# 12 of 40 units' column sums per quad moved from TensorE to GpSimd additions, and one-pass sums of following values

## The chip, the cores and the metric

The kernel runs on one core of one Trainium2 chip. Its time is the device time in microseconds of one execution, as the median of several runs; the profile is one more execution, taken by the hardware profiler.

## What is computed

4096 tokens (2 sequences of 2048) with 512 features pass four layers with a residual each: a convolution with blockwise attention, routed experts, a second attention, and the same experts again. The change touches only the second attention:

```python
x = x + _L0_attn_a_ref(_layernorm(x, axis=-1), ...)
x = x + _L0_ffn_ref(_layernorm(x, axis=-1), ...)
x = x + _L0_attn_b_ref(_layernorm(x, axis=-1), ...)
x = x + _L0_ffn_ref(_layernorm(x, axis=-1), ...)
...
q = (x @ Wq).reshape(B, T, H, Dh)      # H = 16 heads of Dh = 32
k = (x @ Wk).reshape(B, T, H, Dh)
v = (x @ Wv).reshape(B, T, H, Dh)
scores = jnp.einsum('bthd,bshd->bhts', q, k)
mask = jnp.tril(jnp.ones((T, T), dtype=scores.dtype))
scores = scores * mask
attn = jax.nn.softmax(scores / T ** 0.5, axis=-1)
out = jnp.einsum('bhts,bshd->bthd', attn, v).reshape(B, T, H * Dh)
return out @ Wo
```

The mask multiplies: a later key has the score 0, not minus infinity, and still takes part in the softmax. So each query needs the sum of the values that follow it, weighted with one common exponential, and their count.

## The kernel before, in words

Six stages follow each other, each with its own buffers and semaphores: `conv_attention`, `routed_experts`, `project_qkv`, `causal_product_attention`, `project_context`, `routed_experts`. Within a stage the five engines each run their own list of instructions, written out by hand, in order; semaphores are the only link between them.

**Projection (`project_qkv`, L1135).** Eight chunks of 512 tokens, from the last to the first. In a chunk TensorE projects queries, values and keys with three one-pass (f32r) matmuls for each product: both factors are split into a high and a low part (`Split`, `product`, L55). ScalarE copies a high part out of a bank (`highs`), VectorE subtracts it to get the low part (`lows`). Then TensorE transposes the next chunk (`turn_x`) and makes the sums of following values: for each of four tiles of 128 tokens one fp32 matmul of the values with a triangle of ones (`after`, L1318), and one of a running rest with all ones (`ones`, L1319). GpSimd makes the rest: `rest[n + 1] = rest[n] + values[t]` (L1252). VectorE copies the values out of their banks (L1375), ScalarE the sums (L1346). SyncE stores queries, keys (both parts), values and sums in device memory.

**Attention (`causal_product_attention`, L1385).** The 32 pairs of sequence and head are taken four at a time: 8 quads. In a quad the queries come in 4 chunks of 512 (c), and chunk c meets 4c + 4 tiles of 128 keys (j). A pair (c, j) is a unit: 40 units in a quad, chunk 0 has units 0 to 3, chunk 1 units 4 to 11, chunk 2 units 12 to 23, chunk 3 units 24 to 39. The last four units of a chunk lie on the diagonal and are 512, 384, 256 and 128 queries wide, the others 512.

The function `for_quads` (L1554) writes the units of the first quad, a loop over the six middle quads, and the last quad; each engine has a function `at` that says what it does at unit u:

- TensorE (L1958): scores of heads 0 and 1 of unit u into the two banks 4 and 5 in turn (L1913); one peak entry for a later chunk or the next quad (L1878), into banks 0 to 3; then the products with the values for unit u - 2 (`LAG`, L1932) in bank 6, the scores of heads 2 and 3, and the column sums of unit u - 2 (L1943): a matmul of the exponentials with a column block of ones into bank 7. Products and sums are four fp32 matmuls side by side in the array, two records each. Where unit u - 2 has no sums of its own and an entry is due, scores of heads 2 and 3 come ahead of the products (L1967 to L1972); before the change every unit has sums, so this does not occur.
- ScalarE (L2052): the exponential of each score (L2040) into one of five buffers (`exps`, `KEPT`); unit u waits until the buffer of unit u - 5 has been used. At a chunk's end it copies the products and sums out (L2046, L2050), and the transposed ones (L2014, L2016).
- VectorE (L2110): the maximum of each peak entry (L2079), for the softmax; the reciprocals of a chunk's sums at unit end + 5 (`invert_sums`, `LAG + 3`).
- GpSimd (L1838): the mask of the exponentials of each diagonal unit (L1796), the weighting of the later values at the fourth unit of a chunk (L1781, L1786), the addition of that part at the chunk's end + 4 (`add_later`, L1822, L1823), the division at the end + 6 (`normalise`, `LAG + 4`, L1832).
- SyncE: loads for the next quad, the peak row, and the store of a chunk's result.

The first quad differs: its entries are dealt over the units by L1451 to L1458, often two at a time. The last quad has entries for its own chunk 3 only, up to unit 14.

Code for shared sums is in the kernel already: for units in `SHARED`, GpSimd adds the exponentials into one buffer (`add_share`, L1800), their column sums are left out, and at the second diagonal unit of the chunk (`flushes`, L1492) TensorE sums that buffer once (`add_columns(g, c, shared, ...)`, L1954). Before the change `SHARED` is empty.

## Time and profile before

| | |
|---|---|
| median of 3 runs | 2821.03 us (2819.36 to 2827.0) |
| the profiled execution, device time | 2826.23 us |
| its span, first to last instruction | 2824.6 us |
| granted TensorE clock, mean | 0.943 |
| TensorE matmul busy | 2547.2 us, 90% |
| VectorE, ScalarE, GpSimd busy | 1457.0, 1091.5, 690.6 us |
| projection, attention begin at about | 750 us, 1125 us |

Busy times are averages over stages with different limits, so the stretches and single units below say more. PE is TensorE's matmuls, PEld its weight loads, DVE is VectorE, ACT ScalarE, POOL GpSimd, SP SyncE. L1943 is line 1943 of the kernel. A timeline row has the start and the time that it covers; with x8 it merges eight instructions of one kind, and its time reaches from the first start to the last end. Matmuls overlap, so the start of the next kind tells more than the end. In brackets stands the idle time of the engine before the row, and what ended it. PEclk is the share of 2.4 GHz that TensorE was granted.

### The profile page before, as it was taken

To read this page: it belongs to the slowest core of one execution; us is meant where nothing else is said; L and a number is where in the kernel's file an instruction comes from. 1 tells how busy PE (TensorE), PEld (TensorE's weight loads), DVE (VectorE), ACT (ScalarE), POOL (GpSimd) and SP (SyncE) were. 2 spreads that over 40 slices of the span, in tenths; PEclk is the share of its full clock that TensorE was granted. 3 is DMA by queue.
4 is the path that set the end of the run, shared out by engine and by line. 5 is a ranking of instruction groups with operands and counts; after the bars stand their busy time and mean duration, and the time that the engine had idled before them with its cause. 6 is when DMAs were issued, how large, how long until landed. Compare 5 with 4: busy or idle time off the path is not lost. (4 is left out here: it accounts for less than half of the span.)

```text
span 2824.6 us, 42256 instructions
## 1 busy us (share of the span) xinstructions
PE 2547.2 (90%) x15264; PEld 1478.9 (52%) x15264; DVE 1457.0 (52%) x1770; ACT 1091.5 (39%) x2555; POOL 690.6 (24%) x548
## 2 busy tenths in 40 slices
PE   6999998699799999178899999999999999796999
PEld 5777776477577776022233333333333333374777
DVE  4555555567343322256666565666566651144764
ACT  3454544111022121024465555555565556311111
POOL 1334332223034231111131313131312222101321
PEclk9999998799899999568899999999999999898999
DMA  4111200332344444722242424242324220263332
GB/s 118 45 45 45 89 30 30 108 132 91 134 155 170 167 173 155 159 47 55 51 100 61 105 57 103 54 100 66 81 75 87 57 57 16 98 234 130 97 132 74
DMA packets 180901, 267.02 MB, mean 95 GB/s; under 512 B 11408, under 2 KB 67472, under 8 KB 180752
## 3 DMA queue, kind: packets, MB, share of 16 engines
q1 hardware_dynamic: 178576, 256.62, 30.7%
q0 software_dynamic: 2176, 8.39, 0.9%
q8 instruction: 97, 1.59, 0.2%
q14 instruction: 52, 0.43, 0.1%
HBM read 172.43 MB, written 92.27 MB: 94 GB/s over the span
## 5 line engine op out<-in xcount | busy, mean ns | idle before, releaser
L2040 ACT ACTIVATE exps_b<-banks_b 128x512 f32<-128x512 f32 (+3 forms) x1280 | 616.4, 532 | 557.0 <-PE banks_b L1913 553.9
L2079 DVE TENSOR_REDUCE piece_peaks_b<-banks_b 128x4 f32<-128x2048 f32 x192 | 440.3, 2293 | 365.7 <-PE banks_b L1878 365.7
L1913 PE MATMUL banks_b<-queries_b,keys_b 97*128 97x512 f32 (+3 forms) x1280 | 464.9, 437 | 58.9 <-DMA queries_b<-minus_peaks_T_b 32.7
L1913 PEld LDWEIGHTS banks_b<-queries_b,keys_b 97*128 97x128 f32 x1280 | 206.0, 195 | 510.4 <-ACT exps_b L2040 384.6
L1796 POOL TENSOR_TENSOR exps_b<-exps_b,since_b 128x512 f32<-128x512 f32 x128 | 163.7, 1279 | 700.7 <-ACT exps_b L2040 700.7
L1932 PE MATMUL banks_b<-exps_b,values_b 128*32 128x512 f32 (+3 forms) x2560 | 315.7, 567 | 0.4 <-POOL exps_b L1796 0.2
L1943 PE MATMUL banks_b<-exps_b,ones_b 128*32 128x512 f32 (+3 forms) x2560 | 312.0, 561 | 0.0
L1878 PE MATMUL banks_b<-keys_high_b,queries_high_b 32*128 32x512 f32 (+3 forms) x1664 | 158.6, 423 | 57.4 <-DVE piece_peaks_b L2079 20.6
L1878 PEld LDWEIGHTS banks_b<-keys_high_b,queries_high_b 32*128 32x128 f32 x1664 | 73.5, 193 | 156.9 <-issue 77.1
L1008 ACT ACTIVATE xT_high_e<-banks_e 128x512 fp32r<-128x512 f32 x64 | 34.3, 601 | 282.0 <-PE banks_e L202 282.0
L401 POOL TENSOR_TENSOR probs_a<-probs_a,over_sums_a 128x512 f32<-128x512 f32 x64 | 66.0, 1042 | 283.9 <-DVE over_sums_a L729 283.9
L2081 DVE TENSOR_TENSOR scratch_b<-banks_b,upto_b 128x2048 f32<-128x2048 f32 x32 | 73.3, 2292 | 86.7 <-PE banks_b L1878 86.7
L628 ACT ACTIVATE probs_a<-masked_a,minus_peak_a 128x128 f32<-128x128 f32 x256 | 99.0, 394 | 42.0 <-DVE minus_peak_a L724 42.0
L1943 PEld LDWEIGHTS banks_b<-exps_b,ones_b 128*32 128x32 f32 x2560 | 51.6, 110 | 99.8 <-issue 93.7
L57 PE MATMUL banks_e<-up_high_we,hiddenT_high_e 128*128 128x512 f32 x256 | 101.8, 398 | 0.2
L1087 DVE TENSOR_TENSOR hidden_e<-banks_e,gate_e 128x512 f32<-128x512 f32 x64 | 43.8, 690 | 111.3 <-PE banks_e L59 111.3
L59 PE MATMUL banks_e<-up_low_we,hiddenT_high_e 128*128 128x512 f32 x256 | 100.7, 393 | 0.0
L59 PE MATMUL banks_e<-down_low_we,xT_high_e 128*128 128x512 f32 x256 | 100.6, 393 | 0.0
L57 PE MATMUL banks_e<-down_high_we,xT_high_e 128*128 128x512 f32 x256 | 100.4, 392 | 0.2 <-DVE down_low_we L88 0.2
L58 PE MATMUL banks_e<-down_high_we,xT_low_e 128*128 128x512 f32 x256 | 100.5, 393 | 0.0
L58 PE MATMUL banks_e<-up_high_we,hiddenT_low_e 128*128 128x512 f32 x256 | 100.2, 391 | 0.0
L1932 PEld LDWEIGHTS banks_b<-exps_b,values_b 128*32 128x32 f32 x2560 | 51.5, 110 | 69.4 <-issue 45.7
(259 smaller groups left out, 4492.1 us busy)
## 6 DMA issues: line engine op xcount, KB each, us to landing
queries_b<-qT SPq DMA_DIRECT2D x96, 256.0 KB, 5.2
keys_b<-kT SPq DMA_DIRECT2D x96, 256.0 KB, 5.4
x_e<-x SPq DMA_DIRECT2D x16, 1024.0 KB, 6.0
result_e<-x SPq DMA_DIRECT2D x16, 1024.0 KB, 5.5
x_a<-x SPq DMA_DIRECT2D x8, 1024.0 KB, 7.8
result_a<-x SPq DMA_DIRECT2D x8, 1024.0 KB, 5.4
x<-result_a SPq DMA_DIRECT2D x8, 1024.0 KB, 4.3
x<-result_e SPq DMA_DIRECT2D x8, 1024.0 KB, 7.5
```

The lines of the kernel that those rows point to most:

```text
L57: pe.matmul(out, stationary.high[at], moving.high[mv], start=first, stop=False)
L58: pe.matmul(out, stationary.low[at], moving.high[mv], start=False, stop=False)
L59: return pe.matmul(out, stationary.high[at], moving.low[mv], start=False, stop=last)
L628: done = act.activation(probs[e][h][:, t, :], masked[h][:, t, :], ACT.Exp, bias=minus_peak[e][h][:, t : t + 1], scale=A_SCALE, accum_out=s ...
L1796: pool.tensor_tensor(corner, corner, since[:].rearrange("p (a q) -> p a q", a=1).broadcast_to([P, QUAD, P]), ALU.mult).then_inc(diagonal_m ...
L1878: last = pe.matmul(banks[:, h, P * at : P * (at + tiles)], queries_high[rows, tile(i)], keys_high[eq][rows, P * j : P * (j + tiles)], star ...
L1913: pe.matmul(out[:, 0 : CHUNK - q0], keys[0 : ROWS + 1, j // TT, h, tile(j % TT)], queries[0 : ROWS + 1, c, h, q0:], start=True, stop=True, ...
L1932: last = pe.matmul(banks[rows, OUT_BANK, CHUNK - width :], values[e][:, j, rows], exps[u % KEPT][:, h, 0:width], start=j == 0, stop=j == T ...
L1943: done = pe.matmul(banks[B_DIM * h : B_DIM * (h + 1), SUM_BANK, CHUNK - width :], ones[:], what[:, h, 0:width], start=first, stop=last,)
L2040: act.activation(exps[u % KEPT][:, h, 0:width], bank[:, 0:width], ACT.Exp, scale=B_SCALE).then_inc(bank_drained, 1)
L2079: dve.tensor_reduce(piece_peaks[:, :, a, 3 + k], four, AX.X, ALU.max).then_inc(entry_taken, 1)
L2081: dve.tensor_tensor(scratch[:].rearrange("p h (t s) -> p h t s", s=P), four.rearrange("p h (t s) -> p h t s", s=P), upto[:].rearrange("p ( ...
```

## The change

In the projection the values and the rest are also split into high and low parts, and the fp32 matmuls with `after` and `ones` become four one-pass matmuls for each tile. ScalarE copies the values and their high parts out of the banks, VectorE writes the low parts, ScalarE takes the high parts of the rest, GpSimd their low parts. In the attention 15 units of a quad are listed in `SHARED`: 3 in chunk 1, 5 in chunk 2, 7 in chunk 3. Chunk 1 to 3 each then have one flush. That is 12 additions of 128x2048 by GpSimd and 12 column sums less by TensorE in a quad. Reciprocals, division and store come two units later, and in GpSimd's list the division stands ahead of the addition of the later part.

```diff
@@ -1151,15 +1151,19 @@
         identity = sbuf("identity", [P, P])
         after = sbuf("after", [P, P])
         ones = sbuf("ones", [P, P])
+        after_mask = sbuf("after_mask", [P, P], f32r)
+        all_ones = sbuf("all_ones", [P, P], f32r)
         follows = sbuf("follows", [P, CHUNKS])
         norm = Norm(nc, ctx, "p")
         xT = Split(sbuf, "xT", [P, KT, CHUNK])
         queries, keys = (Split(sbuf, n, [P, KT, CHUNK]) for n in ("queries", "keys"))
         values = sbuf("values", [P, TT, D])
+        value_parts = Split(sbuf, "value_parts", [P, TT, D])
         rest = sbuf("rest", [P, TT + 1, D])
+        rest_parts = Split(sbuf, "rest_parts", [P, TT, D])
         sums = sbuf("sums", [P, TT, D])
         weights = Weights(sem, [
             (split, w[n].rearrange("(k p) n -> p k n", p=P), to[:])
@@ -1171,6 +1175,7 @@
         sums_filled, sums_drained, rest_ready = sem("sums_filled"), sem("sums_drained"), sem("rest_ready")
         queries_stored, keys_stored = sem("queries_stored"), sem("keys_stored")
         values_stored, sums_stored = sem("values_stored"), sem("sums_stored")
+        value_high, rest_high, rest_low = sem("value_high"), sem("rest_high"), sem("rest_low")
         Q0, V0, K0, X0, TILES, BEFORE = 0, 4, 8, 12, 16, 4
@@ -1242,6 +1247,7 @@
                 wait_for(pool, sums_filled, TT * i)
                 wait_for(pool, rest_ready, RESTS * i)
+                wait_for(pool, rest_low, TT * i)
                 pool.tensor_tensor(
                     rest[:, 0, :], rest[:, TT, :], follows[:, bass.ds(i, 1)].broadcast_to([P, D]), ALU.mult
                 ).then_inc(rest_ready, 1)
@@ -1250,6 +1256,11 @@
                     pool.wait_ge(rest_ready, RESTS * i + n + 1)
                     pool.tensor_tensor(rest[:, n + 1, :], rest[:, n, :], values[:, t, :], ALU.add).then_inc(rest_ready, 1)
+                for n in range(TT):
+                    pool.wait_ge(rest_high, TT * i + n + 1)
+                    pool.tensor_tensor(
+                        rest_parts.low[:, n, :], rest[:, n, :], rest_parts.high[:, n, :].bitcast(fp32), ALU.subtract
+                    ).then_inc(rest_low, 1)
                 if norms_more(i):
                     pool.wait_ge(bank_filled, tiles_before(i) + X0 + KT)
@@ -1268,7 +1279,7 @@
             pe.wait_ge(constants_loaded, 16 * 3)
             pe.wait_ge(norm.xn_ready, 1)
             turn_x()
-            pe.wait_ge(ones_set, 2)
+            pe.wait_ge(ones_set, 4)
             def step(i, last):
                 start = tiles_before(i)
@@ -1313,10 +1324,12 @@
                 pe.wait_ge(bank_drained, start + K0 + KT)
                 for n, t in enumerate(from_last):
-                    pe.wait_ge(rest_ready, RESTS * i + n + 1)
+                    pe.wait_ge(rest_low, TT * i + n + 1)
                     out = banks[:, SUM_BANK + n, :]
-                    pe.matmul(out, after[:], values[:, t, :], start=True, stop=False)
-                    pe.matmul(out, ones[:], rest[:, n, :], start=False, stop=True).then_inc(sums_filled, 1)
+                    pe.matmul(out, after_mask[:], value_parts.high[:, t, :], start=True, stop=False)
+                    pe.matmul(out, after_mask[:], value_parts.low[:, t, :], start=False, stop=False)
+                    pe.matmul(out, all_ones[:], rest_parts.high[:, n, :], start=False, stop=False)
+                    pe.matmul(out, all_ones[:], rest_parts.low[:, n, :], start=False, stop=True).then_inc(sums_filled, 1)
             all_steps(pe, step)
@@ -1328,6 +1341,10 @@
                     act.activation(split.high[:, k, :], banks[:, bank + k, :], ACT.Copy).then_inc(high_ready, 1)
             highs(0, xT, X_BANK)
+            act.wait_ge(constants_loaded, 16 * 3)
+            act.wait_ge(ones_set, 2)
+            act.activation(after_mask[:], after[:], ACT.Copy).then_inc(ones_set, 1)
+            act.activation(all_ones[:], ones[:], ACT.Copy).then_inc(ones_set, 1)
             for n in range(3):
                 weights.write_high(act, n)
@@ -1336,6 +1353,16 @@
                 wait_for(act, queries_stored, 16 * STORES * i)
                 highs(start + Q0, queries, Q_BANK)
+                wait_for(act, values_stored, 16 * i)
+                wait_for(act, sums_filled, TT * i)
+                wait_for(act, rest_ready, RESTS * i)
+                for n, t in enumerate(from_last):
+                    act.wait_ge(bank_filled, start + V0 + n + 1)
+                    act.activation(values[:, t, :], banks[:, V_BANK + n, :], ACT.Copy)
+                    act.activation(value_parts.high[:, t, :], banks[:, V_BANK + n, :], ACT.Copy).then_inc(value_high, 1)
+                for n in range(TT):
+                    act.wait_ge(rest_ready, RESTS * i + n + 1)
+                    act.activation(rest_parts.high[:, n, :], rest[:, n, :], ACT.Copy).then_inc(rest_high, 1)
                 wait_for(act, keys_stored, 16 * STORES * i)
                 highs(start + K0, keys, K_BANK)
                 if not last:
@@ -1367,12 +1394,12 @@
                 start, high = tiles_before(i), KT + HIGHS * i
                 lows(high, queries, Q_BANK)
-                wait_for(dve, values_stored, 16 * i)
                 wait_for(dve, sums_filled, TT * i)
-                wait_for(dve, rest_ready, RESTS * i)
                 for n, t in enumerate(from_last):
-                    dve.wait_ge(bank_filled, start + V0 + n + 1)
-                    dve.tensor_copy(values[:, t, :], banks[:, V_BANK + n, :]).then_inc(bank_drained, 1)
+                    dve.wait_ge(value_high, TT * i + n + 1)
+                    dve.tensor_tensor(
+                        value_parts.low[:, t, :], banks[:, V_BANK + n, :], value_parts.high[:, t, :].bitcast(fp32), ALU.subtract
+                    ).then_inc(bank_drained, 1)
                 if norms_more(i):
                     norm.take_moments(dve, i + 2)
                 lows(high + KT, keys, K_BANK)
@@ -1419,10 +1446,10 @@
         LAG = 2
         KEPT = 5
         AHEAD = 23
-        TAIL = LAG + 5
-        SHARED = {0: (), 1: (), 2: (), 3: ()}
+        TAIL = LAG + 7
+        SHARED = {0: (), 1: (0, 1, 3), 2: (0, 1, 3, 5, 7), 3: (0, 1, 3, 5, 7, 9, 11)}
         SHARED_UNITS = [units.index((c, j)) for c in range(QC) for j in SHARED[c]]
         def query_start(c, j):
@@ -1732,7 +1759,7 @@
                         wait_for(sp, later_part_ready, QC * g + c)
                         load_later(g + (c + 1) // QC, (c + 1) % QC)
-                    if u == end_unit[c] + LAG + 5:
+                    if u == end_unit[c] + LAG + 7:
                         sp.wait_ge(chunk_out, QC * g + c + 1)
                         sp.dma_start(by_token(context, g, TT * c, TT), out[c % 2][:]).then_inc(stored[c % 2], 16)
                 if g + 1 == QUADS:
@@ -1844,10 +1871,10 @@
                     for c in range(QC):
                         if u == first_unit[c] + 3:
                             weigh_later(g, c)
+                for c in ends_at(u, phase, LAG + 6):
+                    normalise(g, int(u < LAG + 6), c)
                 for c in ends_at(u, phase, LAG + 2):
                     add_later(g, phase, int(u < LAG + 2), c)
-                for c in ends_at(u, phase, LAG + 4):
-                    normalise(g, int(u < LAG + 4), c)
             for_quads(pool, at)
@@ -2112,8 +2139,8 @@
                     take_entry(g + ahead, n)
                     if n in last_entry:
                         finish_peaks(g + ahead, last_entry.index(n))
-                for c in ends_at(u, phase, LAG + 3):
-                    invert_sums(g, int(u < LAG + 3), c)
+                for c in ends_at(u, phase, LAG + 5):
+                    invert_sums(g, int(u < LAG + 5), c)
             for_quads(dve, at)
```

## Rows read from the trace of the kernel before

**Rows 1.** Busy time by stretch: window, length, busy us (instructions) per engine, PEclk, DMA.

```profile
822.80:1118.10 295.30, 293.90 (x1218) 220.42 (x1216) 87.84 (x152) 63.03 (x111) 97.74 (x64) 1.00 0.46 167
...
1182.50:1409.90 227.40, 185.13 (x1119) 62.40 (x1119) 137.63 (x77) 84.17 (x188) 31.81 (x33) 0.77 0.19 46
...
1409.90:1554.50 144.60, 141.74 (x1049) 49.74 (x1045) 89.16 (x52) 84.97 (x188) 35.45 (x37) 1.00 0.35 81
...
1704.80:1854.00 149.20, 146.72 (x1045) 51.37 (x1045) 89.15 (x52) 84.90 (x188) 34.45 (x36) 0.96 0.31 77
```

**Rows 2.** Timeline, projection, one chunk: start, us, engine, line, operation.

```profile
936.02 0.40 PE L58 MATMUL banks_p<-Wv_high_p,xT_low_p 128*128 128x512 f32 x1
936.25 0.40 PE L59 MATMUL banks_p<-Wv_low_p,xT_high_p 128*128 128x512 f32 x1
...
937.54 5.40 POOL L1252 TENSOR_TENSOR rest_p<-rest_p,values_p 128x512 f32<-128x512 f32 x4 [18.99 <-DVE values_p L1375]
...
949.43 1.03 PE L1318 MATMUL banks_p<-values_p,after_p 128*128 128x512 f32 x2
...
956.54 0.39 PE L58 MATMUL banks_p<-xT_high_p,Wq_low_p 128*128 128x512 f32 x1
```

**Rows 3.** Timeline, one full-width unit with an entry, third quad.

```profile
1673.45 0.73 PE L1913 MATMUL banks_b<-queries_b,keys_b 97*128 97x512 f32 x2
...
1674.11 0.51 PE L1878 MATMUL banks_b<-keys_high_b,queries_high_b 32*128 32x512 f32 x4
...
1674.55 1.07 PE L1932 MATMUL banks_b<-exps_b,values_b 128*32 128x512 f32 x8
...
1674.67 2.29 DVE L2079 TENSOR_REDUCE piece_peaks_b<-banks_b 128x4 f32<-128x2048 f32 x1 [1.47 <-PE banks_b L1878]
...
1676.21 1.07 PE L1943 MATMUL banks_b<-exps_b,ones_b 128*32 128x512 f32 x8
...
1677.21 0.73 PE L1913 MATMUL banks_b<-queries_b,keys_b 97*128 97x512 f32 x2
```

**Rows 4.** Timeline, from one unit's second pair of scores to the next's first.

```profile
1644.50 0.74 PE L1913 MATMUL banks_b<-queries_b,keys_b 97*128 97x512 f32 x2
...
1645.04 1.08 ACT L2040 ACTIVATE exps_b<-banks_b 128x512 f32<-128x512 f32 x2 [0.47 <-PE banks_b L1913]
...
1646.18 0.19 PEld L1913 LDWEIGHTS banks_b<-queries_b,keys_b 97*128 97x128 f32 x1 [0.25 <-ACT exps_b L2040]
```

**Rows 5.** Groups of instructions by form, GpSimd, whole span: busy us, mean ns.

```profile
L1796 POOL TENSOR_TENSOR exps_b<-exps_b,since_b 128x512 f32<-128x512 f32 x128 | 163.7, 1279 | 700.7 <-ACT exps_b L2040 700.7
...
L174 POOL TENSOR_TENSOR xn_e<-x_e,moments_e 128x2048 f32<-128x2048 f32 x14 | 50.5, 3606 | 0.0
...
L1823 POOL TENSOR_TENSOR numerator_b<-turned_out_b,later_part_b 128x512 f32<-128x512 f32 x32 | 40.9, 1279 | 0.0
...
L407 POOL TENSOR_TENSOR result_a<-result_a,proj_b_a 128x2048 f32<-128x2048 f32 x8 | 36.9, 4617 | 0.0
...
L1786 POOL TENSOR_TENSOR later_part_b<-later_values_b,later_weight_b 128x512 f32<-128x512 f32 x32 | 34.5, 1077 | 0.0
...
L1832 POOL TENSOR_TENSOR out_b<-numerator_b,over_sum_b 128x512 f32<-128x512 f32 x32 | 33.6, 1050 | 94.6 <-DVE over_sum_b L2108 94.6
```

**Rows 6.** Timeline, third quad, chunk 1: third unit, fourth unit, seventh unit's products.

```profile
1576.35 0.99 PE L1913 MATMUL banks_b<-queries_b,keys_b 97*128 97x512 f32 x2
...
1581.71 0.73 PE L1913 MATMUL banks_b<-queries_b,keys_b 97*128 97x512 f32 x2 [0.25 <-ACT turned_out_b L2014]
...
1593.62 1.06 PE L1932 MATMUL banks_b<-exps_b,values_b 128*32 128x512 f32 x8
```

**Rows 7.** Timeline, TensorE behind two gaps, fourth quad and first quad.

```profile
1704.79 1.22 PE L1913 MATMUL banks_b<-queries_b,keys_b 97*128 97x512 f32 x2 [2.76 <-issue]
...
1319.87 0.67 PE L1878 MATMUL banks_b<-keys_high_b,queries_high_b 32*128 32x128 f32 x16 [2.12 <-DVE piece_peaks_b L2095]
...
1320.47 1.06 PE L1932 MATMUL banks_b<-exps_b,values_b 128*32 128x512 f32 x8
```

## The prediction

> **What bounds the kernel now.** I read the busy times by stretch first, then single units of the attention loop in the timeline, then the forms that GpSimd runs. The stretches [rows 1] say that TensorE is the bound in both places that the change touches: in the projection it is busy 293.9 of 295.3 us, in a steady quad 141.7 of 144.6 us, while VectorE has 89, ScalarE 85 and GpSimd 35 us of work there. Only the first quad is different (227.4 us, mean clock 0.77): it waits often. The reader should see that GpSimd has three quarters of its time free, but also that this says nothing on whether it is free at the right moment.
>
> Projection [rows 2]: one-pass matmuls start every 0.233 us (936.02 to 936.25). The sums of following values start at 949.43 and the second projection matmul behind them at 956.54, so they take 956.54 - 0.23 - 949.43 = 6.88 us a chunk, eight two-record matmuls of 0.86 us.
>
> Attention [rows 3]: a full-width unit with a peak entry goes from 1673.45 to 1677.21, 3.76 us: two scores with the entry's start behind them 0.66, entry 0.44, value products 1.00, two scores 0.66, column sums 1.00 (1676.21 to 1677.21). TensorE never waits in it. But the exponentials are close behind it [rows 4]: scores of heads 2 and 3 start at 1644.50, their two exponentials run from 1645.04 to 1646.12, and the weights of the next unit's second score, which takes the bank of head 3, are loaded at 1646.18. So of four scores in a row the fourth starts no earlier than 1.68 us behind the first, and the third no earlier than some 1.19 us (0.54 until the exponential starts, 0.6 for it, 0.06 to release). In rows 3 the sums and products stand between the pairs and hide this.
>
> **The change, projection.** Sixteen one-pass matmuls at 0.233 us make 3.73 us instead of 6.88: 3.15 us a chunk, 25.2 us for eight. The new chain behind them: ScalarE takes two copies of each value tile (0.6 us each) and VectorE a subtraction where it had a copy, so GpSimd's four additions start about 1.1 us later than at 937.54 [rows 2]. They take 5.4 us, the four new subtractions behind them 4 x 1.3 = 5.2 us, so the last low part is there at 949.2. TensorE needs the first at 949.43 and the last at 952.2. ScalarE now waits for the additions with its first key copy queued behind (942.5 instead of 939.5), VectorE's key subtraction behind that; they catch up by the third key tile (945.1), before TensorE asks. The next chunk's queries wait for three sums to be drained, which is just in time. What pays is the start: two more copies ahead of the first weight, 0.4 us. Net 25 us (bounds 20 and 25).
>
> **The change, attention.** Per quad 15 of the 40 units lose their column sums and three flushes come in, 12 x 1.00 us net on TensorE. GpSimd gets 12 additions of 128x2048. No such addition of two whole tiles is in the trace. Bounds: 3.6 us (a subtraction of that size with one value per row) and four times 1.28 = 5.1 us [rows 5]. I take 4.6, the addition with one repeated operand. With it GpSimd has 35 + 55 = 90 us of work in a quad.
>
> Now unit by unit for a steady quad; the unit in which TensorE drops the sums is two behind the shared one.
> - Nine full-width units with an entry. They now run scores, entry, scores, products. By rows 4 the third score starts at 1.19 instead of 1.10 and the fourth at 1.68, products from 2.00 to 3.00: the unit takes 3.00, not 2.76. Gain 0.76 each, 6.8 us. VectorE needs 0.56 + 2.29 us from one entry to the next and still fits.
> - Three 384 wide: gain 0.87 each, 2.6 us.
> - The third unit of each chunk: there ScalarE copies the former chunk's result ahead of its first exponential, and the third score now stands ahead of the products and needs that exponential. Between 0 and 1.00 us is gained in each; I take nearly nothing in two of them and all in chunk 2, where a late entry delays TensorE beyond the exponential: together 1.4 us.
> - Flushes: they fall into the narrow unit that ends a chunk, where nothing hides them: 3.0 us back.
> - A new wait. With the fourth unit of chunk 1, GpSimd's queue holds the addition, the weighting of the later values (0.2 + 1.04), the division of the quad before (1.0) which the change puts there, the addition of the later part (0.2 + 1.25), and only then the mask of unit 4 (1.28). Counted from the start of the chunk's third unit, 1576.35, the fourth starts at 5.36 and the masked products at 17.27 [rows 6]. With the gains above the fourth starts at 5.2, its exponentials are done at 5.2 + 2.85 = 8.05, and the queue of 4.6 + 1.24 + 1.0 + 1.45 + 1.28 = 9.6 us [rows 5] ends at 17.6. TensorE, which by then has gained 0.15 + 0.76 + 0.87 = 1.8 us, is there at 15.5. It stands 2.1 us, with the products, two scores and the sums queued behind. At the same point of chunk 2 only a division lies between addition and mask, in chunk 3 nothing; counted alike, the mask is ready about 1.0 and 1.4 us ahead.
>
> A steady quad gains 10.8 - 3.0 - 2.1 = 5.7 us. The ends of the price of the addition (3.6 and 5.1) make that 6.7 and 5.2. The other new waits cost nothing: exponentials wait for an addition three units old, the first addition of a chunk for sums that TensorE finished one unit before, each flush for an addition more than three units old. The reciprocals two units later keep VectorE from standing behind a late GpSimd, with entries queued behind it; without it this would cost. SyncE's store of a result, moved two units, holds loads needed a quad later.
>
> The clock. The steady quad that starts after a 2.76 us gap has 149.2 us instead of 144.6, with its first scores at 1.22 us a pair instead of 0.73 [rows 1, 3, 7]: the granted clock fell to 1.2 GHz there (mean of the quad 0.96), and that cost 4.6 us. After a gap of 2.12 us in the first quad the products still took 1.06 us [rows 7], so it stayed at 2.4. The new 2.1 us gap lies near the second, so of its bounds 0 and 4.6 I take 1 us a quad.
>
> The price of the addition, once more. VectorE's pass over 2048 elements takes 2.29 us [rows 3], GpSimd's rows say 3.6 to 5.1. The Trainium skill speaks against this placement: GPSIMD Engine Reference (section 4.1, Engine selection) sends elementwise additions to VectorE, as GpSimd is about twice as slow with two inputs, and its section 3.1 has 4.50 us for this very size. By that figure a quad would stand 2.0 instead of 2.1 us and the sum would be 0.7 us better; by the row of 5.1 us, 3.5 us worse. The rule costs nothing as long as GpSimd's idle time holds the additions.
>
> Last quad: from unit 15 on it has no entries, a unit takes 3.76 - 0.44 = 3.32 and with the spacing of rows 4 not under 3.00, so these units give 0.3 each: 5.6 - 3.0 - 2.1 - 1 = -0.5. First quad: many units wait for VectorE's entries, and there dropped sums only lengthen the wait; bounds -3 and 12 us, I take 4, nearer the wait-bound end.
>
> **Sum.** 25 + 6 x (5.7 - 1.0) - 0.5 + 4 = 56.7 us. The profiled execution took 2826.2 us (span 2824.6), 5.2 above the median of 2821.03, so it would be about 2769.5; on the median, 2764.3.
>
> **Rivals.**
> - *All of TensorE's relief comes out.* The exponentials and GpSimd never gate: 8 x 12 x 1.00 + 25 = 121 us, 2700. For it speaks that TensorE is the bound and that GpSimd is idle three quarters of the time. Against it rows 4 and the queue above. 0.12.
> - *The clock falls behind every new gap.* Seven quads pay 4.6 instead of 1 us: 25 us back, 2790. For it speaks the gap of 2.76 us, against it that of 2.12. 0.18.
> - *Slower: VectorE and GpSimd exclude each other.* The place is the 24 units a quad between a chunk's first unit and its last shared one. If an addition and an entry cannot run together, a unit costs 2.29 + 4.6 / 2 = 4.59 us instead of 3.76. That is 20 us a quad slower, with the flushes 23; six quads 138, less the projection's 25: about 2934. It decides from about a third of the additions on (a unit of 4.59 against 3.38 forecast, 24 x 6 of them, is 174 us against 57). Against it: VectorE is busy for 89 of 144.6 us of a steady quad, and yet the 128 masks have a mean of 1279 ns, as the additions of that size [rows 1, 5]. 0.04. The Trainium skill, SBUF — State Buffer (section SBUF: two separate sides), says that the two engines share a port pair that one holds for a whole instruction, but of VectorE's instructions only those with two SBUF inputs or in a two-port mode take it. By that the entries, which read PSUM, are free of it; the masks' even times agree.
> - *The attention does not move.* The waits I count at one place occur at all three and eat the quad's gain, or the units stay as long: only the projection remains, 2796, or with a little more loss nothing that can be seen. 0.06 for the part within 0.3% of before.
>
> **Numbers.** Forecast 0.60 (2750 to 2780 by the bounds of its terms), 2700 with 0.12, 2790 with 0.18, slower 0.04, no visible change 0.06. I call 0.3%, some 8.5 us, what a measurement of this kernel can tell from no change. The range goes from 2705, which takes in most of the first rival, to 2798; left out are the slower and the unchanged case and some of each tail, under 0.2. Faster 0.90, same 0.06, slower 0.04.
>
> **What would show it.** In the projection: the sums' matmuls at 0.233 us, chunks of 39.1 instead of 42.2 us (295.3 / 7), no wait of TensorE on the low parts. In a steady quad: units of 3.00 and 3.76 in turn; additions of 4.6 us, 96 in all; TensorE waiting about 2 us on GpSimd's mask in the seventh unit of chunk 1, once a quad; a quad of some 139 us. Wrong would be: additions far from 4.6 us, VectorE's entries longer than 2.29 us, units of 2.76 us (then the first rival), a mean clock under 0.93 in steady quads (the second), or waits on the masks in chunks 2 and 3.

## The result, and the profile after

The changed kernel takes 2803.88 us (median of 6 runs, 2797.92 to 2812.83), the kernel before on the same chip 2820.2 us (2814.54 to 2827.0). The ratio is 0.9938 with an interval of 0.9921 to 0.9955: some 16 us faster, where 57 were forecast. 2804 lies outside the range of 2705 to 2798. Two executions further below, one of e9 with 12938 us and one of e10 with 5507, were in a slow state, and the ratios leave them out.

The profiled execution of the changed kernel took 2812.83 us (span 2811.1, mean clock 0.924 instead of 0.943), 9 us above its own median. So lengths are read from it by stage, and the total from the medians. The six executions of the change had mean clocks of 0.924 to 0.932, so the lower clock is not peculiar to this one.

First the busy times by stretch, for the kernel before in the six steady quads together and in the last quad (its projection and first quad are in [rows 1]). The columns are length, busy time of PE, PEld, DVE, ACT and POOL with their instructions, the granted clock, the DMA share and GB/s.

```profile
1409.90:2295.00 885.10, 863.75 (x6268) 302.55 (x6264) 534.91 (x312) 509.84 (x1128) 212.46 (x217) 0.98 0.33 78
2295.00:2429.30 134.30, 131.46 (x901) 44.07 (x901) 32.18 (x20) 83.25 (x181) 35.16 (x36) 0.99 0.11 26
```

The same view of the changed kernel: seven of the projection's chunks, the first quad, the six steady quads, the last quad.

```profile
823.90:1097.60 273.70, 272.29 (x1219) 219.76 (x1217) 87.79 (x152) 108.90 (x195) 132.72 (x92) 1.00 0.49 180
...
1160.60:1397.50 236.90, 192.59 (x1023) 68.04 (x1023) 137.73 (x77) 84.20 (x188) 86.67 (x45) 0.68 0.19 44
...
1397.50:2279.80 882.30, 837.93 (x5693) 307.75 (x5689) 534.21 (x312) 510.90 (x1128) 537.26 (x289) 0.95 0.33 78
2279.80:2413.80 134.00, 123.13 (x797) 43.20 (x797) 32.07 (x20) 83.29 (x181) 88.29 (x48) 0.99 0.11 26
```

The projection does what was forecast: 273.7 instead of 295.3 us for seven chunks [rows 1], 39.10 us each. The attention does not. Of the six steady quads 575 matmuls are gone, yet they take 882.3 instead of 885.1 us: 2.8 us gained, where 28 were forecast. The reader should look at the clock beside it. A mean of 0.95 over 882.3 us means 2 x 0.05 x 882.3 = 88 us at 1.2 GHz; before it was 2 x 0.02 x 885.1 = 35 us. In 53 us more at half speed TensorE can do some 27 us of work less. The first quad took 236.9 instead of 227.4 us, the last 134.0 instead of 134.3.

The additions, from the page's table of costly groups:

```profile
L2106 DVE TENSOR_REDUCE piece_peaks_b<-banks_b 128x4 f32<-128x2048 f32 x192 | 440.3, 2293 | 349.8 <-PE banks_b L1905 349.8
...
L1841 POOL TENSOR_TENSOR shared_b<-shared_b,exps_b 128x2048 f32<-128x2048 f32 x72 | 329.0, 4569 | 180.0 <-ACT exps_b L2067 179.5
...
L1823 POOL TENSOR_TENSOR exps_b<-exps_b,since_b 128x512 f32<-128x512 f32 x128 | 162.7, 1277 | 268.6 <-ACT exps_b L2067 268.6
...
L1841 POOL TENSOR_TENSOR shared_b<-exps_b 128x2048 f32<-128x2048 f32 x24 | 109.0, 4544 | 136.9 <-ACT exps_b L2067 136.9
```

They take 4.57 and 4.54 us (forecast 4.6), 96 in all. An addition runs for 2.3 us of its time, on average, beside an entry of VectorE, and the entries still take 2.29 us, those wholly inside an addition at most 2.30. So the two engines do not exclude each other here. The Trainium skill, GPSIMD Engine Reference (section 3.1), has 4.50 us for such an addition; the trace agrees within 2%.

The sums of following values in the projection, in the timeline:

```profile
902.13 0.49 PE L1329 MATMUL banks_p<-value_parts_high_p,after_mask_p 128*128 128x512 f32 x1
...
902.45 0.39 PE L1330 MATMUL banks_p<-value_parts_low_p,after_mask_p 128*128 128x512 f32 x1
...
902.68 0.39 PE L1331 MATMUL banks_p<-rest_parts_high_p,all_ones_p 128*128 128x512 f32 x1
...
902.92 0.40 PE L1332 MATMUL banks_p<-rest_parts_low_p,all_ones_p 128*128 128x512 f32 x1
...
905.95 0.43 PE L57 MATMUL banks_p<-xT_high_p,Wq_high_p 128*128 128x512 f32 x1
```

Behind the first they start 0.23 us apart, and sixteen of them take 3.8 us instead of 6.9 [rows 2]. None waits for a low part of the values or of the rest; the only waits ahead of them are two for the keys' low parts, 3.3 us in all, as in the kernel before.

A full-width unit whose sums are left out, in the timeline of PE:

```profile
1512.26 0.73 PE L1940 MATMUL banks_b<-queries_b,keys_b 97*128 97x512 f32 x2
1512.92 0.50 PE L1905 MATMUL banks_b<-keys_high_b,queries_high_b 32*128 32x512 f32 x4
1513.44 0.98 PE L1940 MATMUL banks_b<-queries_b,keys_b 97*128 97x512 f32 x2
1514.35 1.06 PE L1959 MATMUL banks_b<-exps_b,values_b 128*32 128x512 f32 x8
1515.35 0.73 PE L1940 MATMUL banks_b<-queries_b,keys_b 97*128 97x512 f32 x2
```

Scores, entry, scores, products: 1515.35 - 1512.26 = 3.09 us, where 3.00 was forecast and 3.76 stood before [rows 3]. The second pair of scores lasts 0.98 instead of 0.73 us: it is held by the exponentials, as [rows 4] said.

The new stand, in the fourth to seventh unit of chunk 1:

```profile
1425.97 4.58 POOL L1841 TENSOR_TENSOR shared_b<-shared_b,exps_b 128x2048 f32<-128x2048 f32 x1 [4.48 <-ACT exps_b L2067]
...
1430.67 1.08 POOL L1813 TENSOR_TENSOR later_part_b<-later_values_b,later_weight_b 128x512 f32<-128x512 f32 x1
...
1431.70 1.05 POOL L1859 TENSOR_TENSOR out_b<-numerator_b,over_sum_b 128x512 f32<-128x512 f32 x1
...
1433.08 1.27 POOL L1850 TENSOR_TENSOR numerator_b<-turned_out_b,later_part_b 128x512 f32<-128x512 f32 x1
...
1434.30 2.49 POOL L1823 TENSOR_TENSOR exps_b<-exps_b,since_b 128x512 f32<-128x512 f32 x2
...
1435.62 1.28 PE L1959 MATMUL banks_b<-exps_b,values_b 128*32 128x512 f32 x8 [1.80 <-POOL exps_b L1823]
...
1437.56 1.94 PE L1970 MATMUL banks_b<-exps_b,ones_b 128*32 128x512 f32 x8
```

Addition, weighting, division, addition of the later part, and only then the mask: GpSimd works from 1425.97 to 1435.6 with no pause over 0.15 us, and TensorE stands 1.80 us before it can take the products. At full clock this unit takes 5.42 instead of 3.29 us, 2.13 more (forecast 2.1). The sums behind it take 1.94 instead of 1.07 us: the clock has fallen. The gap of 2.12 us in [rows 7], behind which it had not, did not carry over to this one of 1.80. But it did not fall every time. In two of the six steady quads the same wait left the clock at 2.4 GHz, as in the fifth quad:

```profile
1877.42 1.06 PE L1959 MATMUL banks_b<-exps_b,values_b 128*32 128x512 f32 x8 [1.83 <-POOL exps_b L1823]
...
1878.85 1.06 PE L1970 MATMUL banks_b<-exps_b,ones_b 128*32 128x512 f32 x8
```

What was not forecast is the third unit of a chunk. Two such units of chunk 3, in two quads, by stretch and then in the timeline of PE:

```profile
1492.75:1498.07 5.32, 4.51 (x25) 1.96 (x25) 3.48 (x3) 4.24 (x10) 4.54 (x1) 1.00 0.33 87
1634.60:1641.16 6.56, 6.00 (x24) 2.66 (x24) 3.48 (x3) 4.18 (x9) 4.54 (x1) 0.74 0.29 70
```

```profile
1494.80 0.99 PE L1940 MATMUL banks_b<-queries_b,keys_b 97*128 97x512 f32 x2 [0.56 <-ACT exps_b L2067]
1495.73 1.07 PE L1959 MATMUL banks_b<-exps_b,values_b 128*32 128x512 f32 x8
...
1636.65 0.99 PE L1940 MATMUL banks_b<-queries_b,keys_b 97*128 97x512 f32 x2 [0.56 <-ACT exps_b L2067]
1637.57 1.85 PE L1959 MATMUL banks_b<-exps_b,values_b 128*32 128x512 f32 x8
1639.36 1.12 PE L1928 MATMUL banks_b<-identity_b,outT_b 128*128 128x128 f32 x4
```

The same list of work, the same wait of 0.56 us, and in one quad the products take 1.07 us, in the other 1.85: the granted clock fell to 1.2 GHz. The wait of 0.56 us is the only one over 0.15 us in the 12 us before. In the kernel before the clock fell in no such unit.

To sum this up I took, for each of the 40 units, the shortest of its six steady instances (from the starts of L1940). These add up to 144.4 us before and 140.2 after: the full-clock gain is 4.2 us a quad, 25 in six. What the six quads took above their shortest instances is 14.1 us in the third units of chunks 1 to 3 and those just behind them (0.1 before), 9.0 us in the seventh and eighth unit of chunk 1 (0 before), and at the loop's jump and behind it about as much in both kernels (16.9 and 18.1).

### The profile page after: what moved, and what is told of

Its sections match the earlier page's. It is cut to its first block and busy times, and to the rows that moved or that the text cites. A ratio compares the mean times of both kernels' runs of the same rounds, so it can differ in the third digit from the quotient of the medians.

```text
span 2811.1 us, 41227 instructions
## 1 busy us (share of the span) xinstructions
PE 2495.4 (89%) x14496; PEld 1489.8 (53%) x14496; DVE 1455.7 (52%) x1770; ACT 1145.3 (41%) x2653; POOL 1163.1 (41%) x676
## 5 line engine op out<-in xcount | busy, mean ns | idle before, releaser
L1940 PE MATMUL banks_b<-queries_b,keys_b 97*128 97x512 f32 (+3 forms) x1280 | 501.0, 455 | 74.5 <-DMA queries_b<-minus_peaks_T_b 33.7
L1940 PEld LDWEIGHTS banks_b<-queries_b,keys_b 97*128 97x128 f32 x1280 | 220.7, 201 | 502.2 <-ACT exps_b L2067 336.3
L1841 POOL TENSOR_TENSOR shared_b<-shared_b,exps_b 128x2048 f32<-128x2048 f32 x72 | 329.0, 4569 | 180.0 <-ACT exps_b L2067 179.5
L1959 PE MATMUL banks_b<-exps_b,values_b 128*32 128x512 f32 (+3 forms) x2560 | 331.4, 593 | 13.4 <-POOL exps_b L1823 12.7
L1970 PE MATMUL banks_b<-exps_b,ones_b 128*32 128x512 f32 (+3 forms) x1600 | 188.4, 546 | 0.0
L1841 POOL TENSOR_TENSOR shared_b<-exps_b 128x2048 f32<-128x2048 f32 x24 | 109.0, 4544 | 136.9 <-ACT exps_b L2067 136.9
```

The source lines that it names most:

```text
L1841: pool.tensor_tensor(shared[:], other[:], exps[u % KEPT][:], ALU.add).then_inc(share_added, 1)
L1940: pe.matmul(out[:, 0 : CHUNK - q0], keys[0 : ROWS + 1, j // TT, h, tile(j % TT)], queries[0 : ROWS + 1, c, h, q0:], start=True, stop=True, ...
L1959: last = pe.matmul(banks[rows, OUT_BANK, CHUNK - width :], values[e][:, j, rows], exps[u % KEPT][:, h, 0:width], start=j == 0, stop=j == T ...
L1970: done = pe.matmul(banks[B_DIM * h : B_DIM * (h + 1), SUM_BANK, CHUNK - width :], ones[:], what[:, h, 0:width], start=first, stop=last,)
```

## Experiments

All ratios are to the kernel before, from runs on the same chip, with their 95% interval.

**e1 and e2, one half of the change each.** e1 is the kernel before with the changed `project_qkv`, e2 the changed kernel with `project_qkv` as before.

```diff
-                    pe.matmul(out, after[:], values[:, t, :], start=True, stop=False)
-                    pe.matmul(out, ones[:], rest[:, n, :], start=False, stop=True).then_inc(sums_filled, 1)
+                    pe.matmul(out, after_mask[:], value_parts.high[:, t, :], start=True, stop=False)
...
+                    pe.matmul(out, all_ones[:], rest_parts.low[:, n, :], start=False, stop=True).then_inc(sums_filled, 1)
```

This is the core of e1 against the kernel before; e2 is the changed kernel with these lines, and all others of the function, turned back.

> Only the one-pass sums of the projection, attention as before. My theory (the projection gained its 24 us as forecast, the attention gave 8 us back): 24 us faster than before, ratio 0.9915, chunks of 39.1 us, every quad as before. Rival (the whole kernel's 16 us are the projection's, part of which is lost behind it): 16 us faster, 0.994.

> Only the shared sums in the attention, projection as before. My theory: 4 to 10 us slower than before, ratio 1.001 to 1.004, the first quad near 237 us instead of 227, the middle ones 145 to 151. Rival (the two parts hinder each other): the attention alone is faster than before by 10 us or more, 0.996.

Measured: e1 2795.59 us, 0.9916 (0.9897 to 0.9935); e2 2827.4 us, 1.0029 (1.0017 to 1.0041). The projection brings 24 us, and the attention costs 8, where 32 of gain were forecast. The two together give the change's 16. In e1's profile the clock falls in the steady quads only behind the loop's jump, in e2's also in the third units and behind the stand. All executions agree on this: the mean clock was 0.943 to 0.948 in the kernel before, 0.942 to 0.948 in e1, and 0.927 to 0.934 in the twelve of e2. The 8 us themselves rest on the medians. In the two profiled executions the attention took 1240.6 us in e2 and 1246.5 before, so single profiles differ by more than these 8 us, and no profile of e2 shows where they sit.

**e3, division and addition of the later part one unit later.** Reciprocals and store move with them. The mask then stands ahead of both in GpSimd's list.

```diff
-                for c in ends_at(u, phase, LAG + 6):
+                for c in ends_at(u, phase, LAG + 7):
...
-                for c in ends_at(u, phase, LAG + 2):
+                for c in ends_at(u, phase, LAG + 3):
...
-                for c in ends_at(u, phase, LAG + 5):
+                for c in ends_at(u, phase, LAG + 6):
                     invert_sums(...)
```

> The change, but addition of the later part, reciprocals and division one unit later, so that they stand behind the mask of the unit after the addition. My theory (the stand at the mask costs 2.1 us in seven quads, and the clock falls behind it): no wait on the mask in the seventh unit of chunk 1, and 15 to 22 us less than the change, about 2784. Rival (the clock falls there because TensorE has less work, not because of the stand): the stand goes, 15 us, but the low-clock stretches only move to other units and eat a part: 2795 to 2804.

Measured: 2779.43 us, 0.9862 (0.9845 to 0.9879). The steady quads of e3 by stretch, and the same place in its timeline:

```profile
1386.40:2250.90 864.50, 828.81 (x5693) 306.08 (x5689) 534.29 (x312) 510.56 (x1128) 537.24 (x289) 0.96 0.33 80
```

```profile
1422.02 1.28 POOL L1823 TENSOR_TENSOR exps_b<-exps_b,since_b 128x512 f32<-128x512 f32 x1
...
1423.26 1.05 POOL L1859 TENSOR_TENSOR out_b<-numerator_b,over_sum_b 128x512 f32<-128x512 f32 x1
...
1424.06 1.06 PE L1959 MATMUL banks_b<-exps_b,values_b 128*32 128x512 f32 x8
...
1424.63 1.28 POOL L1850 TENSOR_TENSOR numerator_b<-turned_out_b,later_part_b 128x512 f32<-128x512 f32 x1
```

The products start without a wait. By the ratios e3 is 21 us faster than the change, 3.0 us in each of seven quads. Six quads take 864.5 instead of 882.3 us: the stand with the clock behind it had cost 17.8 / 6 = 3.0 us a quad, of which 1.5 is clock. The forecast had 2.1 + 1.0. But 2 x 0.04 x 864.5 = 69 us at half clock remain, and counted as above 12 us are still lost in the third units.

**e4, the first quad with idle matmuls.** In the first quad nine of the fifteen dropped sums are done with a block of zeros, to see whether the lost work is what lengthens that quad.

```diff
+                if u in SHARED_UNITS and j >= 3 and phase == FIRST:
+                    for h in range(QUAD):
+                        pe.matmul(banks[...], zeros[:], exps[u % KEPT][:, h, 0:width], start=False, stop=False)
```

> The change, and in the first quad alone nine of the fifteen dropped column sums are done all the same, with a block of zeros in place of ones, so that the result stays. Theory that the first quad got longer since TensorE works less and is granted less clock: the first quad falls from 237 towards 227 us although TensorE has more to do, its mean clock rises from 0.68 towards 0.77. Rival (GpSimd's additions or new waits made it longer): the quad gets longer by up to 9 us, or stays at 237.

Measured: 2798.47 us, 0.9928 (0.9911 to 0.9946). The first quad took 225.9 us, but 225.9 in e2 and 226.5 in e3 without the idle matmuls too. Its mean clock was 0.76, in e2 0.73 and in e3 0.71. Nothing follows from it: this quad took 236.9 us in the change and 225.9 in e2, whose attention has the same lists.

**e5 and e6, the first sharing unit kept on TensorE.** e5 is e3 with the first units of each chunk taken out of `SHARED`, so that the sums stay in the unit in which ScalarE copies out the chunk before. e6 also takes chunk 1 out altogether (`1: ()`). That leaves 9 and 8 additions a quad, where the change has 12; in chunk 1 one and none.

```diff
-        SHARED = {0: (), 1: (0, 1, 3), 2: (0, 1, 3, 5, 7), 3: (0, 1, 3, 5, 7, 9, 11)}
+        SHARED = {0: (), 1: (1, 3), 2: (1, 3, 5, 7), 3: (1, 3, 5, 7, 9, 11)}
...
-                        held_by = before + 1 if opens_sharing(before) else before
+                        held_by = first_unit[opened] + SHARED[opened][1] if opens_sharing(before) else before
```

> As the run with the division one unit later, but the first unit of each chunk keeps its own column sums (units 1, 3, ... are shared), so that the third unit of a chunk, where the granted clock often fell, has its sums back. 9 additions and 9 column sums net a quad instead of 12. My theory (the third units are where the lesser work of TensorE costs its clock): no half-clock stretch in the third units, steady quads 141 to 143 us without the loop's own gap, 5 to 14 us less than that run, about 2770. Rival (more sums dropped is better, the clock falls at random): three sums fewer dropped cost 0.7 us a quad, 2784, and the stretches stay.

> As the run before, and chunk 1 shares nothing, so it has no addition and no flush. Its two dropped sums were worth 0.65 and 0.75 us, its flush cost 0.86 and a short wait on the mask 0.3: my theory says within 2 us of the run before. Rival (every sum dropped counts a full 1.00 us, the flush too): 8 us slower than it.

Measured: e5 2777.67 us, 0.9835 (0.9811 to 0.9858); e6 2778.72 us, 0.9839 (0.9816 to 0.9862). The steady quads of e5, and the third unit of chunk 3 in it, by stretch:

```profile
1389.80:2245.70 855.90, 823.46 (x5837) 298.86 (x5833) 534.22 (x312) 509.53 (x1128) 455.15 (x271) 0.98 0.34 80
...
1479.09:1484.52 5.43, 5.18 (x33) 2.04 (x33) 3.48 (x3) 4.23 (x10) 0.00 (x0) 1.00 0.38 87
```

The third unit of chunk 3 takes 5.43 us with its sums and 5.32 without: they were nearly free there, since ScalarE sets that unit's length, and TensorE is busy 5.18 us of it instead of 4.51. In chunk 1 it is the same (5.36 and 5.31). In chunk 2 dropping them did pay, 0.57 us at full clock. Here is its third unit in e5, and in two quads of the change, one with its clock kept and one without:

```profile
1436.52:1442.40 5.88, 5.22 (x36) 2.14 (x36) 3.96 (x5) 4.22 (x10) 0.00 (x0) 1.00 0.45 132
...
1592.67:1597.97 5.30, 4.54 (x28) 2.06 (x28) 3.95 (x5) 4.22 (x10) 4.56 (x1) 1.00 0.86 191
2038.94:2045.38 6.44, 5.77 (x29) 2.42 (x29) 3.96 (x5) 4.23 (x10) 4.54 (x1) 0.74 0.90 213
```

With the sums the clock fell in no third unit of e5's six steady quads, nor of those of e6 and e10, which keep them too. The quads of e5 take 855.9 us, 8.6 less than in e3 (8 by the ratios of all runs, where 5 to 14 were expected), although TensorE has 144 matmuls more in them: the shortest units add up to 0.75 us a quad more (139.4 against 138.6), and the 12 us lost in third units are gone. The totals of e3 and e5 overlap in their intervals. The quads tell them apart, and so does the mean clock, 0.938 to 0.942 in the five executions of e5 and 0.932 to 0.936 in the four of e3.

Keeping the sums changes three things in a third unit at once: TensorE has more to do, the products stand ahead of the second scores again, and no addition of GpSimd runs there. In chunks 1 and 3 the new order also takes away TensorE's wait of 0.6 us. In chunk 2 it does not: the longest wait is 0.41 us with the sums and without. So that wait is not what decides there. In e8 GpSimd's addition is a quarter as long, and the clock fell all the same. No run takes the three fully apart.

**e7, the delay undone.** The changed kernel with reciprocals, division and store where they were before, and so with the division again behind the addition of the later part in GpSimd's list.

```diff
-                for c in ends_at(u, phase, LAG + 6):
-                    normalise(g, int(u < LAG + 6), c)
...
+                for c in ends_at(u, phase, LAG + 4):
+                    normalise(g, int(u < LAG + 4), c)
...
-                    invert_sums(g, int(u < LAG + 5), c)
+                    invert_sums(g, int(u < LAG + 3), c)
```

> The change with reciprocals, division and store at their old units. My reading of that part: VectorE's reciprocal for chunk 0 stands at the eleventh unit less two, where GpSimd is late with the addition of the later part, and the next entries are queued behind it; the stand at the mask stays. 5 to 20 us slower than the change, 2809 to 2824. Rival (the two units are of no use, the division in the queue ahead of the mask is what costs): 5 to 15 us faster than the change.

Measured: 2835.2 us, 1.0047 (1.0032 to 1.0062), 31 us slower than the change. The groups of PE over the six steady quads of e7, and then the seventh unit of chunk 1 in its timeline:

```profile
L1959 PE MATMUL banks_b<-exps_b,values_b 128*32 128x512 f32 (+3 forms) x1920 | 240.8, 575 | 0.0
...
L1905 PE MATMUL banks_b<-keys_high_b,queries_high_b 32*128 32x512 f32 (+3 forms) x1248 | 114.8, 409 | 41.7 <-DVE piece_peaks_b L2106 27.7 <-DVE piece_peaks_b L2122 11.5 <-DVE piece_peaks_b L2117 2.5
```

```profile
1425.59 1.29 POOL L1850 TENSOR_TENSOR numerator_b<-turned_out_b,later_part_b 128x512 f32<-128x512 f32 x1
...
1426.91 0.25 DVE L2135 RECIPROCAL over_sum_b<-denominator_b 128x16 f32<-128x16 f32 x1 [3.59 <-POOL numerator_b L1850]
1427.08 2.23 DVE L2106 TENSOR_REDUCE piece_peaks_b<-banks_b 128x4 f32<-128x2048 f32 x1
...
1429.37 0.51 PE L1905 MATMUL banks_b<-keys_high_b,queries_high_b 32*128 32x512 f32 x4 [2.53 <-DVE piece_peaks_b L2106]
```

The same view of the changed kernel:

```profile
L1959 PE MATMUL banks_b<-exps_b,values_b 128*32 128x512 f32 (+3 forms) x1920 | 239.6, 573 | 10.9 <-POOL exps_b L1823 10.9
...
L1905 PE MATMUL banks_b<-keys_high_b,queries_high_b 32*128 32x512 f32 (+3 forms) x1248 | 114.3, 408 | 7.7 <-DVE piece_peaks_b L2106 4.5 <-DVE piece_peaks_b L2117 2.5
```

With the old delays VectorE's reciprocal stands 3.59 us for GpSimd, the entry behind it is late, and TensorE waits 2.53 us for the bank. Over six quads the wait for the masks is gone (10.9 to 0) and that for the entries grows by 34 us (7.7 to 41.7). The prediction said that without the delay this would cost; the price is 31 us, more than the 5 to 20 expected before this run, and the stand at the mask did not stay as expected. It turned into the wait for the entries.

**e8, short additions.** Each addition takes the first 128 of 512 columns of a head; the rest of the shared sums is left out, and the buffer is set to ones at the start.

```diff
-                pool.tensor_tensor(shared[:], other[:], exps[u % KEPT][:], ALU.add)
+                pool.tensor_tensor(shared[:, :, 0:P], other[:, :, 0:P], exps[u % KEPT][:, :, 0:P], ALU.add)
```

> The change with additions of a quarter of the width (128 of 512 columns a head; the rest of the sums is left out), so that GpSimd is never late while TensorE runs the same list. My theory: no stand at the mask, as with the division one unit later, 2779, and the half-clock stretches in the third units stay, since they come from TensorE's list. Rival (the additions of 4.6 us hold something else too): under 2770.

Measured: 2775.65 us, 0.9837 (0.9811 to 0.9864). Its steady quads:

```profile
1381.80:2238.00 856.20, 823.05 (x5692) 303.69 (x5689) 534.24 (x312) 510.56 (x1128) 302.20 (x289) 0.97 0.35 80
```

With GpSimd's work cut from 537 to 302 us the stand is gone, and the quads take 856.2 us, no less than e5 with full additions. The sum of shortest units is 138.35 us against 138.6 in e3: beyond the stand, GpSimd's speed sets next to nothing. The clock still falls in third units, six times in six quads (ten times in e3 and in the change). TensorE waits for GpSimd in none of these units, so it isn't such a wait that brings the clock down.

**e9, the delay alone.** The change with `SHARED` empty.

```diff
-        SHARED = {0: (), 1: (0, 1, 3), 2: (0, 1, 3, 5, 7), 3: (0, 1, 3, 5, 7, 9, 11)}
+        SHARED = {0: (), 1: (), 2: (), 3: ()}
```

> The change with an empty list of shared units: one-pass sums of the projection, and reciprocals, division and store two units later, nothing else. My theory (the delay only makes room): the same as the projection's part alone, 0.991 to 0.993 of before. Rival (the delay holds GpSimd's masks or SyncE's loads back by itself): 5 us or more slower than that.

Measured: 2802.06 us, 0.9919 (0.9899 to 0.9938), e1's ratio: the delay costs nothing by itself.

**e10, chunk 1 kept, with the change's own delay.** `SHARED` and `held_by` as in e6, nothing else moved.

```diff
-        SHARED = {0: (), 1: (0, 1, 3), 2: (0, 1, 3, 5, 7), 3: (0, 1, 3, 5, 7, 9, 11)}
+        SHARED = {0: (), 1: (), 2: (1, 3, 5, 7), 3: (1, 3, 5, 7, 9, 11)}
```

> The change with nothing shared in chunk 1 and the first unit of chunks 2 and 3 kept, division where the change has it. Theory: without an addition in chunk 1 the division's place ahead of the mask costs nothing, so this is the same as the run with chunk 1 kept and the division one unit later, 2775 to 2782, no stand at the mask. Rival (the place of the division costs by itself): a wait on the mask and 10 us or more slower.

Measured: 2777.54 us, 0.9832 (0.9816 to 0.9849). Without additions in chunk 1 there is no stand to remove, so e3's shift isn't needed. e5, e6 and e10 cannot be told apart. Each beats both kernels, by some 46 us the kernel before and by 29 the change (2820 x 0.0103), with fewer additions than the change has.

## Why the prediction was wrong

- **Projection, 25 us: right.** e1 measures 24, chunks are 39.10 us long, and no low part is late.
- **Price of the addition, 4.6 us: right** (4.57). VectorE and GpSimd do not exclude each other, so the slower rival falls.
- **Nine full-width units, 6.8 us: the sum right, in part by luck.** They take 3.09 to 3.15 us where 3.00 was forecast, and before they took 3.85 on average (3.64 to 4.12), not 3.76. The two errors of 0.1 us cancel: 6.6 in all by the shortest units. The first rival, in which all relief comes out, falls on them: ScalarE's exponentials space the scores, and in e8, with GpSimd's work cut, these units still take 3.09 us and more.
- **Three 384 wide 2.6, three third units 1.4, flushes -3.0: mis-sized.** They measured 2.3, 0.7 and -2.6, and 0.8 us of small losses at other units had no term at all. With the stand at -2.1 the full-clock gain of a quad is 4.2, not 5.7 us.
- **The stand, -2.1 with 1.0 us of clock: the stand right, the clock short.** The stand measured 2.1 in its unit and its clock 9.0 / 6 = 1.5 us a quad. e3 gives 3.0 us for both together.
- **The failed step: "The new 2.1 us gap lies near the second, so of its bounds 0 and 4.6 I take 1 us a quad."** It looked for the clock's price at one gap only. It also fell in the third units of chunks 1 to 3, which have no gap over 0.63 us: 14.1 us in six quads, with nothing in the sum for it. Together with the 9.0 us behind the stand that is 23 us, where the step had 6. The steady quads' 25 us of full-clock gain went there. Of the 25 us by which six quads missed their forecast (28.2 and 2.8), some 17 are this step and 9 the terms above. In the profiled executions of the change, e2 and e4 (18 steady quads) the clock fell in the third unit of chunk 3 fifteen times, of chunk 2 eleven times, of chunk 1 three times; in those of the kernel before, e1 and e9 (18 quads) never. With the same third units it fell ten times in e3, six in e8 and four in e7, in e7 never in chunk 3. The second rival had the clock's fall but tied it to new gaps alone, and its 2790 us was too little too.
- **The sign I had named for this, a mean clock under 0.93 in steady quads, was set wrongly.** The clock was 0.95, and yet the clock took almost what the second rival had for it (23 us in six quads, where 6 x 4.6 = 28 were its price). I had not worked out what a mean of 0.95 costs: half of 2 x 0.05 x 147 us, 7 us a quad, against some 3 before.
- **First quad, 4 us gained: wrong.** It was 9.5 us longer in the profile of the change. Its length varies: 222 to 227 us in the profiled executions without shared sums (before, e1, e9), 225 to 237 in the nine with them, means 225.0 and 229.8. That is some 5 us lost on average, less than the spread, with a clock of 0.68 to 0.76 instead of 0.77 to 0.78, but e4 did not settle what brings it down. This and why the third unit keeps its clock in some quads stay open. The last quad, forecast at -0.5 us, gained 0.3.

## What to carry to other kernels

Where work is taken off the bounding engine, ask of each unit what then sets its length: where another engine does, the removed work was free, and removing it only makes the engine idle in short pieces. In this kernel TensorE's clock then often fell to half. Work moved to an idle engine is placed by that engine's queue, not by its load: look for what is due right behind it, as the mask here, and let that go first. Turn a mean clock into microseconds before judging it by eye: where TensorE is the bound, half of the time at 1.2 GHz is lost.

## What was unexpected of the hardware

- The granted clock fell to 1.2 GHz in units with no wait over 0.63 us when their column sums were dropped; with the sums kept it stayed at 2.4 GHz in every such unit of the 18 steady quads of e5, e6 and e10. The same list kept its clock in one quad and lost it in the next.
- Behind a wait of 1.80 us the clock fell in the middle of the first products; behind one of 2.12 us in the kernel before [rows 7] it had not, nor in two of the change's six steady quads behind the same wait of 1.80 to 1.83 us. The length of the gap alone does not decide.
